# Piecewise loading of the first two weight chunks, a later place for head 0's vectors and the stacked biases, and edge one-hots of four tiles, in a fused four-layer GNN kernel

### What is the reference?

```python
x = _layernorm(x + L0(x))   # GAT: 8 heads of 768, then ELU, then a GAT of one head
x = _layernorm(x + L1(x))   # typed linear, edge messages, aggregation
x = _layernorm(x + L2(x))   # GAT: 4 heads of 512, then one head
x = _layernorm(x + L3(x))   # relational GAT

# layer 0, one head (gat_conv)
h = (x @ W).reshape(n, heads, out_ch)
alpha_src = jnp.einsum('nhc,hc->nh', h, a_src)
alpha_dst = jnp.einsum('nhc,hc->nh', h, a_dst)
e = jax.nn.leaky_relu(alpha_src[src] + alpha_dst[dst], NEG_SLOPE)
# softmax over the edges of each dst, weighted sum of h[src], + b

# layer 1
all_h = jnp.einsum('ni,tio->tno', x, W_type)      # six node types
h = all_h[node_type] + b_type[node_type]
m_in = jnp.concatenate([h[row], h[col]], axis=1)  # gathered by edge one-hots
m = jax.nn.relu(m_in @ msg_W1 + msg_b1) @ msg_W2 + msg_b2
agg = segment_sum(m * ew, col)
```

### Which lines change?

Chunks 0 and 1 load as three transfers each, one for every block of 128 rows, with a semaphore of their own for the first two. TensorE waits for one block at a time and goes through the blocks with both column halves inside. Head 0's two vectors are issued behind chunk 1 instead of chunk 0, and the four transfers of the stacked biases behind chunk 2 instead of chunk 1. TensorE counts the edges before it transposes the stacked biases instead of after. One instruction of the edge one-hots covers four tiles instead of one, and they are made as eight tiles behind each of two masked inputs instead of six, six and four behind three.

```diff
+PIECED = 2
@@ sync engine
             def chunk(n):
+                if n < PIECED:
+                    for j in range(3):
+                        sp.dma_start(w_of(n)[:, j, :], chunks[n][:, j, :]).then_inc(raw_landed[n % RAW] if j == 2 else ev(f"piece{n}{j}"), 16)
+                    return
                 if n >= RAW:
                     sp.wait_ge(used, n - RAW + 1)
                 sp.dma_start(w_of(n), chunks[n]).then_inc(raw_landed[n % RAW], 16)
@@
                 chunk(n)
-                if n == 0:
+                if n == 1:
                     load_arow(0)
-                if n == 1:
+                if n == 2:
                     sp.dma_start(bst[0:H0 * KT, :], rows_of("L0_gnn_b1")).then_inc(ev("ld_bst"), 16)
                     ...
@@ tensor engine
             def dense(outs, left, n, kts, start, stop, mid=None, halves_out=None):
-                wait_chunk(n)
                 k, c = shape_of(n)
                 w = w_of(n)
+                if n < PIECED:
+                    for j, kt in enumerate(kts):
+                        if j < 2:
+                            pe.wait_ge(ev(f"piece{n}{j}"), 16)
+                        else:
+                            wait_chunk(n)
+                        for o, (a, b) in outs:
+                            last = pe.matmul(o, left(kt), w[:, j, a:b], start=start and j == 0, stop=stop and j == k - 1)
+                    last.then_inc(used, 1)
+                    return
+                wait_chunk(n)
@@
                 if g == 0:
+                    count_edges()
                     pe.wait_ge(ev("ld_bst"), 16 * 4)
                     pe.transpose(SB[:, 1, 0:NB], bst, ident[0:NB, 0:NB]).then_inc(ev("bst"), 1)
-                    count_edges()
@@ vector engine
             def edge_onehots(t):
                 for j in range(2):
-                    ins = dve.tensor_scalar(oh[:, t, j, :], rowT[j][:, t, :], iotap[:, 0:1], None, ALU.is_equal)
-                ins.then_inc(ev("oh_made"), 1)
+                    ins = dve.tensor_scalar(oh[:, t:t + 4, j, :], rowT[j][:, t:t + 4, :], iotap[:, 0:1], None, ALU.is_equal)
+                ins.then_inc(ev("oh_made"), 4)
@@
                 if t < TYPES - 1:
-                    for s in range(6 * (t - 2), min(6 * (t - 2) + 6, ET)):
+                    for s in range(8 * (t - 2), min(8 * (t - 2) + 8, ET), 4):
                         edge_onehots(s)
```

### What does the profiler show before the change?

How to read it: one execution, slowest core, us unless ns; L and a number is a source line. 1 busy time by engine, 2 the same in 40 slices (tenths; PEclk the granted TensorE clock), 3 DMA queues, 4 the chain that set the end, 5 groups by cost and what they waited for, 6 DMA issues and landing times.

```text
span 472.1 us, 5833 instructions
## 1 busy us (share of the span) xinstructions
PE 446.1 (94%) x2322; PEld 333.5 (71%) x2322; DVE 181.6 (38%) x504; ACT 88.7 (19%) x150; POOL 5.6 (1%) x17
## 2 busy tenths in 40 slices
PE   6888999999999999999999989998989999969995
PEld 5555566656666799999589979974456766767573
DVE  5544253154143547820044420053671430073243
ACT  1011011111012400001058821000220102231110
POOL 2000000000000000000000000000000000000000
PEclk9999999999999999999999989999999999999998
DMA  8997999999986405999991003483969928300000
GB/s 281 400 374 205 401 399 402 402 401 402 366 286 235 169 1 205 390 402 398 320 294 41 0 1 135 159 342 132 326 229 405 355 65 282 123 1 1 0 0 33
DMA packets 43474, 110.51 MB, mean 234 GB/s; under 512 B 6340, under 2 KB 6961, under 8 KB 43192
## 3 DMA queue, kind: packets, MB, share of 16 engines
q1 hardware_dynamic: 43016, 110.12, 63.5%
q10 hardware_dynamic: 432, 0.02, 0.1%
HBM read 109.74 MB, written 0.39 MB: 233 GB/s over the span
## 4 chain that ended last, share of the span: by engine, by line
PE 68%; issue 20%; DVE 7%; DMA 2%; ACT 2%; SPq 0%; POOL 0%; POOLq 0%; DVEq 0%
PE AC L385 17%; PE HP L385 16%; PE AC L582 10%; PE TP L455 3%; DMA raw<-L_gnn_W_dram 2%; PE AC L640 2%; PE SB L665 2%; PE HP L665 2%; PE TP L665 2%; PE AC L690 2%; PE SB L385 2%; PE TP L631 2%; PE SB L392 1%; PE SB L631 1%; PE HP L631 1%
## 5 line engine op out<-in xcount | busy, mean ns | idle before, releaser
L385 PE MATMUL HP<-raw,xT 128*128 128x384 f32 (+1 forms) x312 | 110.3, 505 | 1.6 <-DMA raw<-L_gnn_W_dram 1.4
L385 PEld LDWEIGHTS HP<-raw,xT 128*128 128x128 f32 x312 | 58.2, 192 | 44.3 <-issue 12.4
L385 PE MATMUL AC<-raw,elT 128*128 128x384 f32 x256 | 85.6, 486 | 0.0
L385 PEld LDWEIGHTS AC<-raw,elT 128*128 128x128 f32 x256 | 47.2, 190 | 29.2 <-issue 0.4
L582 PE MATMUL AC<-lay,raw 128*128 128x128 f32 x432 | 49.0, 276 | 0.5 <-DVE lay L1288 0.5
L582 PEld LDWEIGHTS AC<-lay,raw 128*128 128x128 f32 x432 | 48.5, 192 | 0.9 <-issue 0.9
L1116 DVE CUSTOM_DVE_ANT_0 tmp<-Hs,G 128x768 f32<-128x768 f32 (+1 forms) x24 | 20.9, 870 | 71.0 <-ACT Hs L884 70.6
L392 PE MATMUL SB<-ident,ones 128*128 128x128 f32 x190 | 24.4, 286 | 0.0
L392 PEld LDWEIGHTS SB<-ident,ones 128*128 128x128 f32 x190 | 23.6, 201 | 0.7
L1343 DVE TENSOR_TENSOR el<-tmp,el 128x768 fp32r<-128x768 f32 x16 | 15.3, 958 | 18.0 <-ACT el L981 16.9
L884 ACT ACTIVATE Hs<-HP 128x768 f32<-128x768 f32 (+1 forms) x12 | 8.9, 739 | 47.7 <-PE HP L385 47.7
(11 more groups left out here) (198 smaller groups left out, 485.1 us busy)
## 6 DMA issues: line engine op xcount, KB each, us to landing
raw<-L_gnn_W_dram SPq DMA_DIRECT2D x44, 1152.0 KB, 13.2
raw<-L_gnn_W_type_dram SPq DMA_DIRECT2D x12, 1152.0 KB, 5.9
raw<-L_gnn_W_dram SPq DMA_DIRECT2D x16, 768.0 KB, 5.5
raw<-L_gnn_msg_W_dram SPq DMA_DIRECT2D x6, 1152.0 KB, 13.2
raw<-L_gnn_agg_W_dram SPq DMA_DIRECT2D x4, 1152.0 KB, 6.2
G<-L_gnn_a_src_dram SPq DMA_DIRECT2D x10, 384.0 KB, 13.3
G<-L_gnn_a_dst_dram SPq DMA_DIRECT2D x10, 384.0 KB, 13.3
raw<-L_gnn_out_W_dram SPq DMA_DIRECT2D x2, 1152.0 KB, 5.4
```

The costliest lines, as they stand in the source:

```text
L385: last = pe.matmul(o, left(kt), w[:, j, a:b], start=start and j == 0, stop=stop and j == k - 1)
```

### How fast was the old version?

| what | value |
|---|---|
| time, median of 3 runs | 474.78 us (473.69 to 475.36) |
| the profiled execution's own time | 473.9 us |
| its span | 472.1 us |
| TensorE matmul busy (PE) | 446.1 us, 94% |
| VectorE busy (DVE) | 181.6 us, 38% |
| ScalarE busy (ACT) | 88.7 us, 19% |
| HBM read | 109.74 MB, 233 GB/s over the span |
| share of the chain that ended last | PE 68%, issue 20%, DVE 7%, DMA 2%, ACT 2% |

### Did it help?

The edit hardly moved the run time (-0.47%).

The changed kernel takes 472.26 us (median of ten runs, 471.16 to 474.78) against 474.74 us before (473.04 to 476.14): a ratio of 0.9953, 95% interval 0.9931 to 0.9976. That is faster by 2.5 us, with 1.1 to 3.3 us in the interval. The profiled execution took 472.51 us with a span of 470.7 us, so the two profiled executions differ by 1.4 us.

What follows compares the result with a forecast made beforehand. The prediction took the kernel's start to be bound by the arrival of weights. Its sum was 474.8 - 1.4 (wait for the second chunk) - 0 (first chunk's pieces) + 0 (one-hots); it forecast 473.3 us, range 472.3 to 474.7.

Steps and rivals of the forecast that it cites:

- The cause: Start, head 0's product: with the vectors behind the second chunk, TensorE's 1.39 us wait for that chunk goes.
- It travels to the end: After head 0's product: all that follows moves up; nothing later takes the 1.4 us back, as no other chunk is waited for.
- The step on the pieces: Start: piece loading of the first chunk brings nothing (0), since dummy matmuls hold TensorE from 5.39 to about 8 us.
- The size of the gain: Whole kernel: 1.4 us, as large as the 0.3% bound; faster 0.50, same 0.45, slower 0.05.
- The landing times by bytes: Start, weight queue: second chunk in at about 9.8 us, vectors and stacked biases near 12 and 15 us.
- The one-hots: VectorE's edge one-hots: off the path, +0; wide ones up to 1.4 us each, eight tiles 5.5 us.

### Why was the prediction right, and where its steps were not?

The prediction was a gain of 1.4 us from one cause: TensorE's wait for the second weight chunk would go, and nothing later would take it back. The time came out at 472.26 us, with a forecast of 473.3: at the very lower end of the range of 472.3 to 474.7 (0.04 us under it, far less than the scatter of the runs), with a gain of 2.5 us where 1.4 were forecast. So the cause was right and the size was too small; the sum's own terms, 474.8 - 1.4, give 473.4.

- **The cause holds.** The main cause of the gain is TensorE's idle time between the first two chunks of head 0's product, 1.39 us in one profile of the kernel before and 1.19 in another; it is gone, and the work behind the product starts at 15.96 and 15.61 us instead of 17.71 and 17.86. Made longer, the same wait costs more: with another 0.79 MB ahead of chunk 1 the wait was 3.46 us in an execution of 476.84 us, and the median of six was 479.5 us.
- **It travels to the end, nearly.** TensorE's lead over the kernel before was 1.75 us right behind head 0's product, 1.75 us at 223 us and 1.46 us near the end of the run. In a second pair of profiles it was 2.25 us behind the product and 2.30 us near the end. No later weight chunk is waited for, as forecast.
- **The step on the pieces left out those of chunk 1.** The prediction gave the whole gain to the order (vectors behind chunk 1), nothing to loading chunk 0 by pieces, and did not price the pieces of chunk 1. On its own each of the two edits, moving the vectors or loading both chunks by pieces, brought a ratio of 0.9953, as much as both. For chunk 0 the step held: with the pieces alone the product began at 7.90 us, as before, behind the dummies. For chunk 1 it did not: the forecast asked when the chunk is complete, and with pieces it counts when the next row block is in; TensorE's list of waits shows none for a block, and the work behind the product began at 16.31 us instead of 17.71 and 17.86. The two edits remove the same wait, so their gains don't add.
- **The size of the gain was small by 1 us, and the runs don't settle all of it.** Medians differ by 2.5 us with an interval of 1.1 to 3.3, so 1.4 is inside it. The profiles show 1.75 to 2.25 us at the end of the product. What exceeds the wait in the profiles is how soon TensorE's matmuls reach full speed: chunk 0's twelve instructions took 4.42, 4.90 and 4.70 us where the code was that of before, and the two chunks' 24 took 7.91 and 7.92 us in two profiles of the changed kernel but 8.35 in a third kernel with the same code up to there, so this scatters from execution to execution; why is not shown. That the wait also costs speed behind it was tried and not found: six dummy matmuls in the wait made no difference clear of the noise (0.9993, interval 0.9977 to 1.0010). What the medians add beyond the profiles goes with the granted clock. Executions at a mean of 0.994 or more over the span, 44 of 83 of the kernel before (pooled over three chips) and 17 of 22 of the changed kernel, averaged 474.0 and 471.9 us: 2.1 us apart, between the two readings of the profiles. The other 39 and 5 were slower in both kernels (475.4 and 474.4 us on average), and they were more frequent before. Where they lost their time no kept profile shows.
- **The landing times by bytes were too early.** The stacked biases were to be in near 15 us, by the bytes ahead of them; with TensorE asking for them first, they were there at 17.94 us, and in the kernel without dummies at 18.67. The second chunk of the kernel before has 0.39 + 1.18 + 0.79 + 1.18 = 3.5 MB up to its end, which the rates of 269 and 343 GB/s put at about 12 us, and it landed at 13.77. The Trainium skill, "DMA: Bandwidth & Descriptors", section "Two DMAs through the same engine are not ordered", says that transfers of a queue start in order on each of the 16 engines but are pipelined, and that nothing orders them across the engines; the 1.8 and 3 us of delay agree with transfers issued later taking a share. So does a reading of one profile each: with the biases issued behind chunk 2 instead of chunk 1, chunk 1's matmuls began at 13.40 us instead of 13.77 and 13.92, and with chunk 1 right behind it chunk 0 came at 8.38 and 8.16 us, where TensorE could begin at 7.95 with the vectors behind it. A delay of each transfer's own would do the same to the landing of a single one; no run tells the two apart. The mistake in the landing times cost nothing only because the change counts the edges first: with the biases transposed first the kernel took 474.45 us, the whole gain gone.
- **The one-hots were free, as forecast, and cheaper than assumed.** A wide instruction took 710 ns, half of the assumed 1.4 us, four of them 2.47 us against 3.03 for twelve narrow ones. The Trainium skill, "VectorE: DVE Perf Modes", section "The TRN2 errata — SBUF-src ops pay a fixed extra latency per instruction", says that VectorE instructions that read SBUF pay a fixed cost each, so that fewer and larger ones pay less of it. The trace agrees: four times the elements took 710 ns against 346. Together with the later biases and the earlier count, and without pieces or moved vectors, they gave a ratio of 0.9991, interval 0.9973 to 1.0009.

### What carries over to other kernels?

Ask of a first product which row block it needs next, not when a whole tile is complete: loading by blocks and moving unrelated loads behind it remove the same wait, so price them together and expect one of them to be enough. A load moved back lands later than the bytes ahead of it say (here by up to 3 us of 18), so put other work between its old place and its consumer. Dummy matmuls in front of a first product are a floor under its start, but they also bring TensorE to full speed: here, with loading by blocks, taking them out moved the product's end by about 1 us and the median by nothing that could be measured; without loading by blocks the product's matmuls then took 10.61 us instead of 7.9, and the whole gain was gone.

### What did the runs show of the hardware that was not expected?

A wait of 3.46 us brought TensorE's granted clock from 1.00 to a mean of 0.61 in the 3 us behind it, that is a part of the stretch at 1.2 instead of 2.4 GHz; chunk 1's matmuls took 5.80 us. The same data, as late, behind 3.5 us of dummy matmuls and a wait of 1.42 us, found it at 1.00 and took 4.11 us. The Trainium skill, "TensorE: Matmul & The Clock Gate", section "HAM oscillation — how this bites in real kernels", describes such a fall behind a wait for a DMA; the trace agrees.

At the very start the granted clock in the windows reads 1.00 while the instructions are slow: twelve instructions of dummies took 2.77 us from 5.29 us on and 1.50 us from 12.58 us on, in one run. TensorE's timeline of the kernel before with dummies in the wait:

```profile
5.29 2.77 PE L392 MATMUL SB<-ident,ones 128*128 128x128 f32 x12
...
12.58 1.50 PE L392 MATMUL SB<-ident,ones 128*128 128x128 f32 x12
```

There the duration of an instruction tells the speed, and the clock column does not. Other parts of the start bear it out: with no dummies and no pieces the product's 24 instructions took 10.61 us instead of 7.91, at a clock column of 1.00.

In layer 1, where the scatter of the messages ends, the clock falls to half for 2 to 4 us in the profiles of both kernels, behind stretches in which TensorE waits for VectorE. Windows before, then after:

```profile
278.00:280.00 2.00, 1.79 (x11) 1.45 (x10) 0.56 (x1) 0.49 (x1) 0.00 (x0) 0.59 0.00 0
280.00:282.00 2.00, 2.00 (x12) 2.00 (x12) 0.00 (x0) 0.00 (x0) 0.00 (x0) 0.55 0.00 0
```

```profile
276.00:278.00 2.00, 1.66 (x12) 1.45 (x12) 0.56 (x1) 0.49 (x1) 0.00 (x0) 0.90 0.00 0
278.00:280.00 2.00, 2.00 (x11) 2.00 (x10) 0.00 (x0) 0.00 (x0) 0.00 (x0) 0.50 0.00 0
280.00:282.00 2.00, 2.00 (x15) 2.00 (x15) 0.00 (x0) 0.00 (x0) 0.00 (x0) 0.75 0.00 0
```

The fall took 0.29 us of the lead of 1.77 us here: by the windows it is about as long in both, but in the changed kernel more of it lies on the 72 matmul instructions of the group at 277.22 us, which take 9.90 us instead of 9.61. In the changed kernel without the dummies in front it began before 276 us and took 1.5 us of a lead of 2.7, so the 0.94 us by which this kernel had led the changed one were gone behind it. In the profiles of two other kernels (two heads' vectors ahead of chunk 1; neither pieces nor dummies) the clock read 1.00 there throughout, and the group of 72 took 8.28 us. What sets its place was not tried; it is one reason why a microsecond at the start is not always a microsecond at the end.
